# Scores issued one slot ahead, a prologue with its norms in a row, and one weight multiply per slot on GpSimd

**Profile.** How to read it: one execution, slowest core, us unless ns; L and a number is a source line. 1 busy time by engine, 2 the same in 40 slices (tenths; PEclk the granted TensorE clock), 3 DMA queues, 4 the chain that set the end, 5 groups by cost and what they waited for, 6 DMA issues and landing times.

```text
span 1567.4 us, 26954 instructions; the slowest of 8 cores (1544.7 to 1567.4 us)
## 1 busy us (share of the span) xinstructions
PE 1345.0 (86%) x9169; PEld 705.2 (45%) x9169; DVE 1178.4 (75%) x1504; ACT 863.3 (55%) x1114; POOL 371.0 (24%) x421
## 2 busy tenths in 40 slices
PE   0652698877786786979999999999999999999997
PEld 0332355554454453434444444444444444444443
DVE  4465678898897988558777777787777777877765
ACT  2545467776676755535555545545555555455542
POOL 5214344444454511011111111111111111111100
PEclk9986799998998998989999999999999999999999
DMA  9965676887998886765544535545446354454443
GB/s 202 219 199 105 166 241 186 225 215 188 205 188 212 219 203 128 159 138 122 116 113 102 114 101 113 113 102 115 113 102 116 100 112 112 101 113 116 89 88 95
DMA packets 253374, 225.96 MB, mean 144 GB/s; under 512 B 202932, under 2 KB 208692, under 8 KB 253240
## 3 DMA queue, kind: packets, MB, share of 16 engines
q1 hardware_dynamic: 222272, 139.49, 38.1%
q0 software_dynamic: 20640, 63.06, 19.6%
q10 hardware_dynamic: 10328, 21.70, 3.9%
HBM read 139.76 MB, written 44.08 MB: 117 GB/s over the span
## 4 chain that ended last, share of the span: by engine, by line
PE 61%; DMA 11%; issue 10%; ACT 8%; DVE 5%; SPq 3%; POOL 1%; ACTq 1%; DVEq 0%; POOLq 0%
PE acc L786 19%; PE psPV L767 18%; PE psS L758 13%; PE psT L758 5%; DMA wrow<-wu 3%; DMA xg<-xin,xidx 3%; PE acc L638 2%; SPq L405 2%; ACT wki L797 2%; DMA wrow<-wg 2%; ACT xn L809 1%; DMA xgk<-xin,xidx 1%; PE acc L692 1%; ACT po L882 1%; PE acc L624 1%
## 5 line engine op out<-in xcount | busy, mean ns | idle before, releaser
L767 PE MATMUL psPV<-wuT,xqT 128*128 128x512 bf16 (+1 forms) x1536 | 335.6, 361 | 0.0
L786 PE MATMUL acc<-wdT,hqT 128*128 128x512 bf16 x1408 | 316.7, 381 | 16.2 <-DMA hqT<-hc 14.5
L758 PE MATMUL psS<-wgT,xqT 128*128 128x512 bf16 x1024 | 241.9, 379 | 0.0
L767 PEld LDWEIGHTS psPV<-wuT,xqT 128*128 128x128 bf16 x1536 | 150.3, 98 | 153.9
L786 PEld LDWEIGHTS acc<-wdT,hqT 128*128 128x128 bf16 x1408 | 138.1, 98 | 178.4 <-issue 20.8
L638 PE MATMUL acc<-xnT,Wq_sb 128*128 128x256 bf16 x1024 | 137.1, 300 | 81.7 <-ACT po L882 68.3
L1032 ACT COPY su<-psPV 128x512 f32<-128x512 f32 (+1 forms) x192 | 105.7, 551 | 153.5 <-PE psPV L767 151.0
L569 POOL DMA_DIRECT2D pp<-xin x32 | 33.0, 1031 | 631.8 <-DMA pp<-partial_dram 631.6
L638 PEld LDWEIGHTS acc<-xnT,Wq_sb 128*128 128x128 bf16 x1024 | 108.1, 108 | 116.1 <-issue 94.7
L758 PEld LDWEIGHTS psS<-wgT,xqT 128*128 128x128 bf16 x1024 | 100.1, 98 | 120.3
L1010 ACT ACTIVATE hki<-sg 128x1408 int16<-128x1408 f32 x64 | 87.7, 1370 | 92.9 <-DVE sg L1315 92.9
(11 more groups left out here) (102 smaller groups left out, 1989.0 us busy)
## 6 DMA issues: line engine op xcount, KB each, us to landing
partial_dram<-po ACTq DMA_DIRECT2D x32, 512.0 KB, 5.9
xb<-xin SPq DMA_DIRECT2D x32, 512.0 KB, 4.1
pp<-partial_dram SPq DMA_DIRECT2D x32, 512.0 KB, 3.9
pp<-xin POOLq DMA_DIRECT2D x32, 512.0 KB, 5.9
out<-pp SPq DMA_DIRECT2D x32, 512.0 KB, 2.6
wrow<-wg SPq DMA_DIRECT2D x22, 512.0 KB
wrow<-wu SPq DMA_DIRECT2D x22, 512.0 KB
wrow<-wd SPq DMA_DIRECT2D x16, 512.0 KB
```

The lines of the kernel that those rows point to most:

```text
L758: m = pe.matmul(psG[g % 3][:, 0:iw], xqT[t % 2][:, k, :], wgT[half][:, k, i0:i0 + iw], start=(k == 0), stop=(k == NKC - 1))
L767: m = pe.matmul(psV[g % 3][:, 0:iw], xqT[t % 2][:, k, :], wuT[half][:, k, i0:i0 + iw], start=(k == 0), stop=(k == NKC - 1))
L786: m = pe.matmul(psD[oc], hqT[u % 3][:, k, :], wdT[:, HB * half + k, 512 * oc:512 * (oc + 1)], start=(half == 0 and k == 0), stop=(half == ...
```

**Starting point.**

| | us |
|---|---|
| time, median of 3 runs (1563.69 to 1601.5) | 1570.09 |
| time of the profiled execution | 1569.09 |
| span of its slowest core (the cores: 1544.7 to 1567.4) | 1567.4 |
| TensorE busy | 1345.0 (86%) |
| VectorE busy | 1178.4 (75%) |
| ScalarE busy | 863.3 (55%) |
| GpSimd busy | 371.0 (24%) |

**Computes.**

```python
xn = layernorm(x)                       # x: 16 x 2048 x 1024
x + attention(xn) + ffn(xn)

# attention: 16 heads of 64, queries in blocks of 64 rows
qkv  = xn @ Wqkv + bqkv
seg  = mapping[rows of the block] // 256
Ksel = k[mapping[seg * 256 + 0, 4, 8, ...]]      # 64 keys per block; same for Vsel
qm   = q[mapping[rows of the block]] * 0.125
sexp = exp(s - max(s))                           # s = qm @ Ksel.T, masked where key >= 2048
out  = (sexp @ Vsel) / (1e-6 + sum(sexp)) @ Wproj + bproj

# ffn: activations and weights go through a 4-bit grid, in blocks of 16
scale = max(max(abs(block)) / 6, 1e-12)
q     = nearest_grid_value(block / scale) * scale
h     = silu(q(xn) @ q(w_gate).T) * (q(xn) @ q(w_up).T)       # 2816 wide
y     = q(h) @ q(w_down).T
```

**Patch.** Scores of slot j+1 are issued in the middle of slot j, and the gathers of keys and values run two slots ahead. Four key tiles of sequence 1 move from the prologue to slots 0 and 1 and their fills to later slots; two more query tiles have gather buffers of their own. The prologue takes 11 chunks, and slots 0 to 30 the other 57. The multiply of the first chunk of each slot moves from VectorE to GpSimd, behind the norm scaling.

```diff
-NPRO = 13
+NPRO = 11
+ON_POOL = [slot_chunks(j)[0] for j in range(NTT) if slot_chunks(j)]
+def more_keys(j):
+    return [("k", 4 + 2 * j), ("k", 5 + 2 * j)] if j < 2 else []
 def more_fills(j):
-    if j < 4:
-        return [("kt", 1, 2 * j), ("kt", 1, 2 * j + 1)]
-    if j < 8:
-        return [("v", 1, j - 4, 0), ("v", 1, j - 4, 1)]
+    if 3 <= j < 6:
+        return [("kt", 1, hp) for hp in range(3 * (j - 3), min(HP, 3 * (j - 2)))]
+    if 6 <= j < 10:
+        return [("v", 1, j - 6, 0), ("v", 1, j - 6, 1)]
...
 # GpSimd, slots
                 for j in range(NTT):
-                    if j + 1 < NTT:
+                    if j + 2 < NTT:
...
-                        pool.wait_ge(s_max.h, j + 1)
                         if j >= 1:
                             pool.wait_ge(pv_pe.h, j)
-                        gather_kv(j + 1)
+                        gather_k(j + 2)
+                        gather_v(j + 2)
                     if j + 7 < NTT:
                         gather_x(("q", j + 7))
                     if j + 6 < NTT:
                         norm_scale(("q", j + 6))
+                    for e in more_keys(j):
+                        norm_scale(e)
+                    if slot_chunks(j):
+                        c = slot_chunks(j)[0]
+                        cw = CHUNKS[c][3]
+                        wr = blocks(wrow[c % 3][:, 0:cw])
+                        pool.wait_ge(w_rc.h, c + 1)
+                        w_vp.inc(pool.tensor_tensor(wr, wr, spread(wrc[c % 2][:, 0:cw // 16], cw // 16), ALU.mult))
...
 # TensorE, slots
+                scores(0)
                 for j in range(NTT + 1):
-                    if j < NTT:
-                        scores(j)
                     if j >= 1:
                         weigh(j - 1)
                     if j + 4 < NTT:
                         turn_x(("q", j + 4))
-                    if j >= 2:
-                        project(j - 2, 0)
-                        project(j - 2, 1)
                     pair = j // 2 + 1
                     if pair < NT:
                         queries(pair, 2 * (j % 2))
                         queries(pair, 2 * (j % 2) + 1)
+                    if j >= 2:
+                        project(j - 2, 0)
+                    if j + 1 < NTT:
+                        scores(j + 1)
+                    if j >= 2:
+                        project(j - 2, 1)
...
 # ScalarE
                 def quant(c):
-                    act.wait_ge(w_v.h, c + 1)
+                    if c in ON_POOL:
+                        act.wait_ge(w_vp.h, ON_POOL.index(c) + 1)
+                    else:
+                        act.wait_ge(w_v.h, c + 1 - len([p for p in ON_POOL if p < c]))
...
 # VectorE, slots
                     if j >= 1:
                         weight_recip(j - 1)
-                    if now:
-                        w_divide(now[0])
                     if j >= 1:
                         attend_out(j - 1)
                     if j + 6 < NTT:
                         norm_stats(("q", j + 6))
                     if len(now) == 2:
                         w_absmax(now[1])
                     if j + 6 < NTT:
                         norm_aggr(("q", j + 6))
+                    for e in more_keys(j):
+                        norm_stats(e)
+                        norm_aggr(e)
                     if len(now) == 2:
                         w_round(now[0])
                         w_scale(now[1])
```

In the prologue the order becomes:

```diff
 # VectorE: norms (numbers in the order of norm_order) behind each chunk
-                behind = {0: [0], 1: [1], 2: [2, 3], 3: [4], 4: [5], 5: [6], 6: [7],
-                          8: [8], 9: [9], 10: [10], 11: [11], 12: [12, 13]}
+                behind = {1: [0, 1, 2, 3], 2: [4, 5], 4: [6, 7], 6: [8], 7: [9]}
 # ScalarE
-                for i in range(3):
-                    quant(i)
-                    apply(("k", i))
-                    untwist_x(("k", i))
-                apply(("k", 3))
-                untwist_x(("k", 3))
+                quant(0)
+                quant(1)
+                apply(("k", 0))
+                apply(("k", 1))
+                untwist_x(("k", 0))
+                apply(("k", 2))
+                untwist_x(("k", 1))
+                apply(("k", 3))
+                untwist_x(("k", 2))
+                untwist_x(("k", 3))
...
```

More of the change, by code:

```diff
@@ L49 @@
 NKT = 8
+def more_keys(j):
+    return [("k", 4 + 2 * j), ("k", 5 + 2 * j)] if j < 2 else []
 def norm_order():
-    order = [("k", i) for i in range(4)] + [("q", j) for j in range(4)]
-    order += [("k", i) for i in range(4, NKT)] + [("q", j) for j in range(4, NTT)]
+    order = [("k", i) for i in range(4)] + [("q", j) for j in range(6)]
+    for j in range(NTT - 6):
+        order += [("q", j + 6)] + more_keys(j)
     return {e: n for n, e in enumerate(order)}
@@ L60 @@
 NORMED = list(NORM)
+RING = [e for e in NORMED if not (e[0] == "k" and e[1] >= 4)]
+PREV = {e: RING[n - 2] if n >= 2 else None for n, e in enumerate(RING)}
 CHUNKS = []
@@ L94, in fill_order @@
     for j in range(NTT + 2):
-        if j >= 2:
-            order += [("p", j - 2, oc) for oc in range(2)]
         pair = j // 2 + 1
@@ L99, in fill_order @@
             order += [("q", pair, 2 * (j % 2) + i) for i in range(2)]
+        if j >= 2:
+            order += [("p", j - 2, oc) for oc in range(2)]
         order += more_fills(j)
@@ L104, in turn_order @@
 def turn_order():
-    order = NORMED[0:NKT + 4]
+    order = NORMED[0:8]
     for j in range(NTT + 1):
@@ L110, in turn_order @@
         if j >= 1:
+            order += more_keys(j - 1)
             order.append(("a", j - 1))
@@ L191, in build_nc @@
     xgk = [rz.place(f"xgk{i}", [128, D], F32) for i in range(NKT)]
+    xnk = [nc.alloc_sbuf_tensor_at(f"xnk{i}", [128, D], BF16, offset=O_W0 + 4096 * (4 + i)) for i in range(4)]
     ktst = rz.place("ktst", [128, NSEG, HP, 64], BF16)
@@ L205, in build_nc @@
     vst = [rk.place(f"vst{i}", [128, HP, 65], BF16) for i in range(3)]
+    lnk = [rk.place(f"lnk{i}", [128, 18], F32) for i in range(4)]
     ra = Region(O_D, O_Q)
@@ L246, in build_nc @@
     wam = rr.place("wam", [128, 64], F32)
-    wrc = rr.place("wrc", [128, 64], F32)
-    xam, xrc = wam, wrc
+    wrc = [rr.place(f"wrc{i}", [128, 64], F32) for i in range(2)]
+    xam, xrc = wam, wrc[0]
     xsc = [rr.place(f"xsc{i}", [128, 64], F32) for i in range(2)]
@@ L341, in raw_x, with raw_there, norm_bufs @@
         def raw_x(e):
-            return xgk[e[1]] if e[0] == "k" else xg[e[1] % 2]
+            if e[0] == "k":
+                return xgk[e[1] % 4]
+            return xgk[e[1] + 2] if 2 <= e[1] < 6 else xg[e[1] % 2]
+        def raw_there(e):
+            if e[0] == "k":
+                return xk_ld[e[1] % 4], 16 * (e[1] // 4 + 1)
+            if 2 <= e[1] < 6:
+                return xk_ld[e[1] + 2], 16
+            return xg_ld[e[1] % 2], 16 * (e[1] // 2 + 1 - (2 if e[1] >= 6 else 0))
+        def norm_bufs(e):
+            if e not in PREV:
+                t = lnk[e[1] - 4]
+                return t[:, 0:14], t[:, 14:18], xnk[e[1] - 4]
+            i = RING.index(e) % 2
+            return lnst[i][:], lnr[i][:], xn[i]
         def value_store(seq, kt, oc):
@@ L451, in gather_x @@
                         col = 20 * (t // 4) + 16 + t % 4
-                        xk_ld[t].inc(pool.indirect_dma_start(
-                            xgk[t][:], None, xin[:, :], IndirectOffsetOnAxis(xidx[:, col:col + 1], 0)), 16)
+                        if t >= 4:
+                            pool.wait_ge(ln_ap.h, NORM[("k", t - 4)] + 1)
                     else:
@@ L456, in gather_x, with gather_k @@
                         col = 20 * (q // NT) + q % NT
[L457 to L462, removed]
+                        if q >= 6:
+                            pool.wait_ge(ln_ap.h, NORM[("q", q - 2 if q >= 8 else q - 6)] + 1)
+                    raw_there(e)[0].inc(pool.indirect_dma_start(
+                        raw_x(e)[:], None, xin[:, :], IndirectOffsetOnAxis(xidx[:, col:col + 1], 0)), 16)
+                def gather_k(j):
                     seq, jj = j // NT, j % NT
@@ L471, in gather_kv, with gather_v @@
                             IndirectOffsetOnAxis(kgi[:, 2 * jj + half:2 * jj + half + 1], 0)), 16)
+                def gather_v(j):
+                    seq, jj = j // NT, j % NT
+                    if j >= 3:
+                        pool.wait_ge(pv_pe.h, j - 2)
                     v_ld[j % 3].inc(pool.indirect_dma_start(
@@ L478, in norm_scale @@
                     n = NORM[e]
-                    mv, o = lnst[n % 2], lnr[n % 2]
+                    mv, o, _ = norm_bufs(e)
                     pool.wait_ge(ln_ag.h, n + 1)
-                    if n >= 2:
-                        pool.wait_ge(ln_ap.h, n - 1)
+                    if PREV.get(e):
+                        pool.wait_ge(ln_ap.h, NORM[PREV[e]] + 1)
                     ln_e.inc(pool.tensor_scalar(o[:, 2:3], mv[:, 13:14], 1e-5, None, ALU.add))
@@ L498, in x_scale, with load_wk @@
```

(137 more changed lines are left out.)

39 lines of the change are left out of this document (9 added, 30 removed).

**After the run.** Change in run time: +5.9%.

The kernel became slower: 1659.43 us (1657.29 to 1815.42) against 1578.62 us in the same rounds, a ratio of 1.0586 with a 95% interval of 1.0530 to 1.0642. The forecast was 1640 us, 1595 to 1690.

A forecast was written before the change was run, and what follows sets the result against it. VectorE's in-order wait at the rounding was taken to bound the attention slots: 123 us added, less 40 for scores and 25 for the prologue, 58 net, 1628 us; a slower GpSimd multiply (1655) moved it to 1640, range 1595 to 1690.

The forecast's parts named there:

- its main step: Attention slots: GpSimd's multiply waits behind the norm scaling, so VectorE stands at the rounding; 123 us net over 22 slots.
- The length of the chain: VectorE's new wait at the rounding, per slot with two chunks and a norm: 6.9 us, 5.6 net of the multiply removed.
- three pieces: Parts of VectorE's wait at the rounding: norm scaling 3.3 us, GpSimd multiply at least 1.23, ScalarE's two passes 2.35.
- The 22 slots with two chunks and a norm: Attention slots where VectorE was to wait 6.9 us more each, 5.6 net of the multiply removed: 123 us.
- The waits for scores: Score maxima in the attention slots: with scores a slot ahead, 40 of VectorE's 47.1 us of waiting go.
- The prologue: Before the slots: fewer gathers, two chunks less and norms in a row take 25 us off.
- The two chunks and four key norms: Work leaving the prologue comes back in the slots, so it adds little either way; no size given.
- The strongest way to the other side: Slots: half of the 123 us hides in existing waits, prologue gives 50: 1540 to 1560 us; faster by over 2%: 0.06.

**Why the prediction was right, and where its terms were off.**

The forecast of 1640 us, 1595 to 1690, held the measured 1659.43 us, and its main step was right. The main cause is the place of GpSimd's multiply behind the norm scaling of the same slot. In order, VectorE's norm aggregate, GpSimd's scaling, its multiply, ScalarE's two passes and VectorE's rounding form one chain, and VectorE stands still for 6.0 to 6.3 us in a regular slot; its waits at the rounding rose from 1.9 to 187.7 us. With the same multiply on the same engine moved ahead of the gather and the scaling the kernel took 1588.1 us; with the multiply back on VectorE it took 1597.5; with the multiply alone added to the kernel before, behind the scaling, 1683.9.

The length of the chain was forecast as 6.9 us from three pieces, and it came out near that by luck, because two errors met. The scaling was taken as 3.3 us, from a slot of the kernel before in which VectorE worked beside it. In the changed kernel VectorE stood still, and the scaling took 1.4 (519.96 to 521.35); with the multiply back on VectorE and projections first, where VectorE worked on, a slot shows 3.3 again (500.03 to 503.35). The multiply was taken as 1.23 us, VectorE's own time, as a lower bound; it took 1.93. The passes were taken as 2.35 us and took 2.6 with their releases (523.33 to 525.97). The Trainium skill, "GPSIMD Engine Reference", section "Elementwise — side-by-side cycle accounting", gives 4497 ns for an add of 2048 elements; half, 2.25 us, is an estimate, and the trace's 1.93 us lies below it.

The 22 slots with two chunks and a norm, at 6.9 us, made 152 us of wait; measured were 187.7 at the rounding. By the order of the roundings in the trace, 138.6 of them fell on the first chunk of those 22 slots, 6.3 a slot in the mean: 5.1 to 6.3 us in 21 of them, and 13.4 in slot 0, where GpSimd still had the prologue's last weight loads and two key norms to do before the multiply. The other 49.1 us lie elsewhere: at the roundings of second chunks, which VectorE multiplies itself (17.9), at the chunk left over from a slot with only one (15.2), and in the four slots behind the last norm (16.0), where ScalarE waits for a projection while the multiply is already done. They are not the work of the multiply's place: with the multiply back on VectorE they were still 44.5 us. The prediction had no term for them.

The waits for scores were taken as 40 us less; they fell by 43.3, from 47.1 to 3.8. The prologue was taken as 25 us less; its end, the first score maximum, came 33.4 us earlier. Both were right in kind. They overlap: 9.7 of the 47.1 us lay ahead of the first maximum and are part of the 33.4, so that 33.6 went in the slots.

The two chunks and four key norms that move from the prologue to the slots were taken to add little. In the slots they cost VectorE 16.0 us of work, as the kernel with every multiply on VectorE and projections first shows (407.5 against 391.5 us). So VectorE's work in the slots fell by 13.7 us and not by the 27 that the forecast took off (22 multiplies of 1.23).

A step was missing: with scores ahead, the queries moved ahead of the first projection, on TensorE and on ScalarE, and the prediction gave this no term. Without the GpSimd multiply it cost some 28 us: the kernel took 1597.5 us (a ratio of 1.0170) with queries first and 1568.4 (0.9992) with projections first. Queries first fill both accumulator banks, projections wait until ScalarE evicts the queries (84.7 us), and ScalarE waits for the projections (86.0 us) before it makes the passes over the chunk. The first-chunk roundings of the 22 slots then still wait 62.8 us without the GpSimd multiply, and 7.5 with projections first. Making the passes before those evictions did not help, it cost 54 us more (1651.5): the projections then waited 122.6 us for a bank.

The sum was 1570 us before, plus 123 for the chain (22 slots of 6.9 us less the multiply removed), less 40 for the scores and 25 for the prologue: 1628, where 1659 were measured. The slots grew by 117.9 us, forecast as 83 (123 less 40). VectorE's times account for some 112 of them: the wait at the rounding grew by 186 us, where 152 were forecast; its work fell by 14, where 27 were; the waits for scores in the slots fell by 34, where 40 were. Its waits in the slots for weight loads and gathers, which the forecast left out, fell by 26 (from 30.3 to 4.2) and kept the miss small. What the order of queries costs beside a late multiply no run shows.

The strongest way to the other side, that half of the added wait would hide in slots that waited anyway and the prologue give 50 us, did not come about: with the multiply alone added to the kernel before, the waits for scores rose from 47.1 to 66.9 us instead of hiding it, and the kernel lost 115 us. The parts do not add: 115 us for the multiply and 28 for the rest are 143, the whole about 90. Two figures suggest why: with scores ahead those 66.9 us are 3.8, and the wait for the multiply and that for the projections end at the same instruction, the first chunk's rounding (138.6 us with both causes in, 62.8 with the order alone). That this makes up the whole difference is not shown.

Scores ahead and the shorter prologue were no gain for the whole even with both causes out: 1568.4 us is the time before, 0.9992 of it, as the slots take back 24.6 of the 35.0 us that the prologue gives.

**What to carry to other kernels.**

Work moved to an idle engine is worth what its new chain allows: look for the last thing that its in-order program does before it, and for who waits behind it. Here 1.2 us of VectorE work per slot were bought with 6 us of VectorE standing still, and the data of the multiply had been ready for 6.8 us. When two engines hand accumulator banks to each other, an order that is free of waits for one product (scores) can put the waits into the ring for another; look at both engines' waits before and after any swap.

**What the runs showed of the hardware.**

GpSimd's instructions took longer where VectorE worked beside them. The multiply of 128x1024 float32 values took 1930 to 1936 ns in all 18 cases between 302 and 611 us of the changed kernel, where VectorE stood waiting. With the multiply moved ahead of the gather and the norm scaling it ran beside VectorE's rescaling and softmax work and took 2708 ns in the median. The power of 128x1 values in the norm scaling took 567 to 570 ns in the median of the four kernels in which VectorE waits at the rounding meanwhile, the changed one among them. It took 1262 in the kernel before and 1416 with the passes ahead of the evictions, where VectorE works on, and 662 with projections first, where single ones range from 567 to 1576. Here are the two lines, before and after:

```profile
L485 POOL TENSOR_TENSOR lnr<-lnr,mhalf x40: 567/1262/1492, 28.7 to 539.2; 128x1 f32<-128x1 f32 x40
```

```profile
L524 POOL TENSOR_TENSOR lnr<-lnr,mhalf x36: 567/567/576, 35.5 to 609.8; 128x1 f32<-128x1 f32 x36
```

The Trainium skill, "SBUF — State Buffer", section "Who interferes with whom", says that a VectorE instruction with two SBUF inputs contends with a GpSimd instruction that reads SBUF. The trace agrees as far as it goes: one slow multiply overlapped VectorE's two-input rescaling for about 0.9 us (470.28 to 471.21) and was 0.78 us longer than the 1.93; no run took that instruction alone away.

TensorE was busy for less of the longer slots (383.1 of 582.8 us, before 356.1 of 464.9), and its granted clock, which has the two levels 1.2 and 2.4 GHz, had a mean of 0.84 of full speed over them, before 0.93. Its busy time rose by 27 us; how much of this is the clock and how much the key tiles that moved into the slots, and what it added to the time, was not tried apart.
